# Attention scores in two row halves with the mask's bias as a bf16 product, and a reordered opening

### Which function is being tuned?

```python
query = layernorm(x) @ w_q.T          # (32, 56, 512): 32 heads of 16
key, value = ctx @ w_k.T, ctx @ w_v.T # (32, 1500, 128): 8 groups of 16
scores = einsum('bghnd,bgsd->bghns', query, key) / 4
scores = where(mask, scores, finfo.min)
out = einsum('bghns,bgsd->bghnd', softmax(scores), value) @ w_out.T
x = x + tanh(g_xattn) * out
# then x + tanh(g_ffn) * (top-2 gated sum of three experts, w1/act/w2, on layernorm(x))
```

### Which lines change?

The scores are formed for two batches at a time. Each product contracts the 64 rows of one half of the key groups, alternately from the upper and the lower half of the rows, and each half writes a bank of its own; the mask's bias is added by a second product of 56 rows in bf16 (an identity against the bias), accumulated in the same bank. QT and KB lose their slot for the halves and are written by one instruction each; their clearing by memset goes. DVE and ACT work on a bank that now holds one half of the groups of two batches. In the opening, ACT turns the context before it rounds the second pair of Wq's slots, and issues w1's load earlier; DVE takes the norm's statistics of the second duo after the norm of Wo; Pool swaps two small steps. In the first turn, ACT rounds the last two slots of Wo between the exponentials, DVE does all scores and then all sums, scales the fourth batch's probabilities itself, takes the attention's norm earlier, splits Wo earlier, and writes the next keys last. The diff, without declarations of semaphores and the general branch:

```diff
+        head_ident = sb("head_ident", [P, U], BF16)
...
+        own_sel = sb("own_sel", [P, S])
...
-        KB = sb("KB", [P, NB, NG, WIN])
+        KB = sb("KB", [P, NB, S, WIN])
+        key_bias = sb("key_bias", [P, WIN], BF16)
...
-        QT = sb("QT", [P, NB, J, HG, NQ])
+        QT = sb("QT", [P, NB, HG, NQ])
...
-        def other(j):
+        def masked(j):
...
-            return slice(HALF * (1 - j), HALF * (1 - j) + NQ)
+            return slice(HALF * j, HALF * j + NQ)
+
+        def pair_scores(rows, i):
+
+            return rows.rearrange("p b (h j s) k -> p (b h) j (s k)", h=HP, j=J)[:, :, i % J, :]
...
+            made(g.tensor_tensor(own_sel[:], group_sel[:, 0:S], group_sel[:, S:NG], ALU.add))
...
-            norm_one(1)
...
+            norm_one(1)
...
-                    for b in range(NB):
+                    for b in range(NB - 1 if turn.kind == "first" else NB):
...
-            sca.wait_ge(slots_cleared, 1)
...
-                r = other(j)
-                a.activation(QT[r, :, j, :, :], ident[r, r].unsqueeze(1).unsqueeze(1).broadcast_to([NQ, NB, HG, NQ]),
-                             ACT.Copy)
+                r = masked(j)
+                a.activation(head_ident[r, :].rearrange("p (a q) -> p a q", a=2),
+                             ident[r, r].unsqueeze(1).broadcast_to([NQ, 2, NQ]), ACT.Copy)
...
-                def exps(b):
-                    taken(sca, turn, f"S{b}")
-                    a.activation(probs[:, b], probs[:, b], ACT.Exp).then_inc(probs_ready, 1)
+                def exps(i):
+                    taken(sca, turn, f"S{i}")
+                    b = i // J * J
+                    at = pair_scores(probs[:, b:b + 2], i)
+                    a.activation(at, at, ACT.Exp).then_inc(probs_ready, 1)
...
-                    for j in range(J):
-                        last = a.activation(QT[own(j), :, j, 2 * i:2 * i + 2, :].rearrange("p b c q -> p c b q"),
-                                            bank[BANK[f"Q{i}"]][own(j), 0:4 * U].rearrange("p (c b q) -> p c b q", c=2, b=NB),
-                                            ACT.Copy, scale=un_q[own(j), 0:1])
-                    last.then_inc(free, 1)
+                    a.activation(QT[:, :, 2 * i:2 * i + 2, :].rearrange("p b c q -> p c b q"),
+                                 bank[BANK[f"Q{i}"]][:, 0:4 * U].rearrange("p (c b q) -> p c b q", c=2, b=NB),
+                                 ACT.Copy, scale=un_q[:, 0:1]).then_inc(free, 1)
...
-                    round_weights(WQ + 2, WO, 1)
+                    sca.dma_start(w_slots[:, W1 + AHEAD:W2 + AHEAD, :], w1).then_inc(w1_loaded, 16)
...
-                    sca.dma_start(w_slots[:, W1 + AHEAD:W2 + AHEAD, :], w1).then_inc(w1_loaded, 16)
+                    round_weights(WQ + 2, WO, 1)
...
-                    normalise(1)
-                    round_weights(WO + 2, W1, 2)
...
-                if turn.this:
+                if turn.kind == "first":
...
+                    round_weights(WO + 2, WO + 3, 2)
...
-                if turn.kind == "first":
+                    round_weights(WO + 3, W1, 2)
+                    exps(2)
+                    exps(3)
...
+                    normalise(1)
+                elif turn.this:
+                    exps(0)
+                    exps(1)
...
-                if turn.this:
+                if turn.this and turn.kind != "first":
...
-            v.memset(KB[:], 0.0)
-            v.memset(QT[:], 0.0).then_inc(slots_cleared, 1)
-            dve.wait_ge(slots_cleared, 1)
...
-            def take_bias(dst, first_key):
+            def take_bias(dst, first_key, j=0):
...
-                for j in range(J):
-                    r = other(j)
-                    last = v.tensor_scalar(dst[r, :, S * j:S * (j + 1), :],
-                                           mask_sb[r, bass.ds(first_key, WIN)].unsqueeze(1).unsqueeze(1)
-                                           .broadcast_to([NQ, NB, S, WIN]), row_any_halves[r, 0:1], BIG, ALU.subtract, ALU.mult)
-                return last
+                r = masked(j)
+                return v.tensor_scalar(dst[r], mask_sb[r, bass.ds(first_key, WIN)], row_any_halves[r, 0:1], BIG,
+                                       ALU.subtract, ALU.mult)
...
-            dve.wait_ge(slots_cleared, 1)
-            take_bias(KB, start).then_inc(bias_ready, 1)
+            take_bias(key_bias, start, 0)
+            take_bias(key_bias, start, 1).then_inc(bias_ready, 1)
...
-                def scores(b):
-                    src = bank[b][0:U, :].rearrange("p (t k) -> p t k", k=WIN)
-                    free = full(dve, turn, f"S{b}")
-                    v.tensor_reduce(top[:, b, :], src, AX.X, ALU.max).then_inc(top_ready, 1)
-                    dve.wait_ge(top_ready, NB * D + b + 1)
-                    v.tensor_tensor(probs[:, b], src, top[:, b, :].unsqueeze(2).broadcast_to([U, HP * J * S, WIN]),
-                                    ALU.subtract).then_inc(free, 1)
+                def scores(i):
+                    src = bank[BANK[f"S{i}"]][0:U, :].rearrange("p (t k) -> p t k", k=WIN)
+                    free = full(dve, turn, f"S{i}")
+                    v.tensor_reduce(top[:, i, :], src, AX.X, ALU.max).then_inc(top_ready, 1)
+                    dve.wait_ge(top_ready, NB * D + i + 1)
+                    b = i // J * J
+                    v.tensor_tensor(pair_scores(probs[:, b:b + 2], i).rearrange("p t (s k) -> p t s k", k=WIN),
+                                    src.rearrange("p (t s) k -> p t s k", s=S),
+                                    top[:, i, :].rearrange("p (t s) -> p t s", s=S).unsqueeze(3)
+                                    .broadcast_to([U, 2 * HP, S, WIN]), ALU.subtract).then_inc(free, 1)
...
+                    dve.wait_ge(probs_ready, NB * D + 2 * u + 2)
...
-                        dve.wait_ge(probs_ready, NB * D + b + 1)
...
-                    spread_keys(KB, bank[BANK["KV"]]).then_inc(free, 1)
+                    v.tensor_tensor(KB[:], bank[BANK["KV"]][:, 0:P].rearrange("p (b k) -> p b k", b=NB).unsqueeze(2)
+                                    .broadcast_to([P, NB, S, WIN]),
+                                    own_sel[:].unsqueeze(1).unsqueeze(3).broadcast_to([P, NB, S, WIN]),
+                                    ALU.mult).then_inc(free, 1)
...
-                    next_stats(1)
...
+                    next_stats(1)
...
-                    if turn.kind == "first":
-                        invert_sums(0)
...
-                    if turn.kind != "first":
-                        invert_sums(0)
+                    invert_sums(0)
...
+                    dve.wait_ge(sums_inverted, 2)
+                    v.tensor_tensor(probs[:, 3], probs[:, 3], sum_rec[:, 3, :].unsqueeze(2).broadcast_to([U, HP * J * S, WIN]),
+                                    ALU.mult).then_inc(fourth_scaled, 1)
+                    if not turn.general:
+                        attention_norm()
...
-                if turn.next and turn.kind != "lead":
+                if turn.kind == "first":
+                    split_weights(WO + 2, W1)
+                if turn.kind == "mid" or turn.kind == "first" and turn.general:
...
-                    attention_norm()
+                    if turn.kind != "first" or turn.general:
+                        attention_norm()
...
-                    split_weights(WO + 2, W1)
...
+                    if not turn.general:
+                        next_keys()
...
-            def score_item(dst, keys, b):
+            def window_scores(dst, i):
+
+                for b in range(i, i + 2):
+                    for hp in range(HP):
+                        c = ((b - i) * HP + hp) * P
+                        for j in range(J):
+                            t.matmul(dst[j][0:U, c:c + P], QT[own(j), b, 2 * hp:2 * hp + 2, :].rearrange("p c q -> p (c q)"),
+                                     KB[own(j), b], start=True, stop=False)
+                        last = [t.matmul(dst[j][0:U, c:c + P], head_ident[masked(j), :],
+                                         key_bias[masked(j), :].unsqueeze(1).broadcast_to([NQ, S, WIN]), start=False, stop=True)
+                                for j in range(J)]
+                return last
+
...
-                def do_scores(b):
-                    done(f"S{b}", score_item(item(f"S{b}"), KB, b))
+                def do_scores(i):
+                    dst = [item(f"S{i + j}") for j in range(J)]
+                    for j, ins in enumerate(window_scores(dst, i)):
+                        done(f"S{i + j}", ins)
...
-                    pe.wait_ge(probs_scaled, NB * D + b + 1)
+                    if turn.kind == "first" and b == NB - 1:
+                        pe.wait_ge(fourth_scaled, 1)
+                    else:
+                        pe.wait_ge(probs_scaled, NB * D + b + (turn.kind == "first"))
...
-                if turn.this:
-                    do_scores(1)
...
-                    do_scores(3)
...
```

(36 more changed lines are left out.)

### Where does the old version spend its time?

One profiled execution on the slowest core, in us unless ns is written; L12 is line 12 of the kernel. 1 busy time (PEld: TensorE's weight loads), 2 busy tenths in 40 slices (PEclk: granted clock), 3 DMA queues, 4 the chain that ended last, 5 costly groups with the idle time before them and its releaser, 6 DMA issues.

```text
span 453.6 us, 9254 instructions
## 1 busy us (share of the span) xinstructions
PE 428.3 (94%) x3437; PEld 352.5 (78%) x3437; DVE 326.0 (72%) x821; ACT 241.1 (53%) x470; POOL 188.3 (42%) x276
## 2 busy tenths in 40 slices
PE   1788899999999999999999999999999999999996
PEld 1677699875899669976899669985899669966963
DVE  6657969799877659485776659485776759495693
ACT  4574667990677234950577334950577326723620
POOL 7413224005850557123850557124850547057250
PEclk9889999999999999999999999999999999999999
DMA  8788111100031003100031003100020002000101
GB/s 281 231 320 247 41 42 25 44 5 0 1 107 47 1 1 105 45 5 1 13 93 48 3 1 106 44 6 0 4 80 6 3 1 82 1 0 1 43 1 46
DMA packets 19674, 24.16 MB, mean 53 GB/s; under 512 B 12120, under 2 KB 12344, under 8 KB 19112
## 3 DMA queue, kind: packets, MB, share of 16 engines
q1 hardware_dynamic: 19192, 17.22, 14.1%
q10 hardware_dynamic: 432, 6.30, 3.6%
HBM read 19.31 MB, written 3.67 MB: 51 GB/s over the span
## 4 chain that ended last, share of the span: by engine, by line
PE 82%; DVE 9%; ACT 4%; issue 2%; POOL 1%; DMA 1%; DVEq 0%; ACTq 0%
PE bank L1490 21%; PE bank L1492 21%; PE bank L1491 21%; PE bank L1499 6%; PE bank L1469 3%; PE bank L1520 2%; PE bank L1506 2%; DVE w_slots L958 2%; PE bank L1478 2%; PE bank L1526 1%; PE bank L1484 1%; ACT w_slots L695 1%; DMA x_sb<-x 1%; PE bank L1704 1%; ACT PT L752 1%
## 5 line engine op out<-in xcount | busy, mean ns | idle before, releaser
L1490 PE MATMUL bank<-hT,w_slots 128*128 128x224 f16 x384 | 99.5, 259 | 0.0
L1492 PE MATMUL bank<-hT,w_slots 128*128 128x224 f16 x384 | 99.5, 259 | 0.0
L1491 PE MATMUL bank<-hT,w_slots 128*128 128x224 f16 x384 | 99.5, 259 | 0.0
L1490 PE MATMUL bank<-w_slots,act 128*112 128x512 f16 x192 | 73.0, 380 | 0.0
L1492 PE MATMUL bank<-w_slots,act 128*112 128x512 f16 x192 | 72.8, 379 | 0.0
L1491 PE MATMUL bank<-w_slots,act 128*112 128x512 f16 x192 | 72.8, 379 | 0.0
L626 POOL TENSOR_TENSOR b_sum<-b_sb,coef 112x512 f32<-112x512 f32 x15 | 15.6, 1039 | 121.2 <-DVE coef L1112 121.2
L900 ACT ACTIVATE h<-x,ln_r 112x512 f32<-112x512 f32 x16 | 13.0, 813 | 95.4 <-POOL ln_r L663 95.4
L639 POOL TENSOR_TENSOR probs<-probs,sum_rec 112x512 f32<-112x512 f32 x32 | 32.6, 1048 | 39.8 <-DVE sum_rec L1078 39.8
L724 ACT ACTIVATE act_t<-bank,b_sb,un_up 128x224 f32<-128x224 f32 x64 | 30.9, 535 | 19.5 <-PE bank L1492 19.4
L632 POOL TENSOR_TENSOR b_sum<-b_sum,b_part 112x512 f32<-112x512 f32 x30 | 40.2, 1339 | 2.4
(11 more groups left out here) (225 smaller groups left out, 1000.5 us busy)
## 6 DMA issues: line engine op xcount, KB each, us to landing
w_slots<-w ACTq DMA_DIRECT2D x2, 3072.0 KB, 11.2
x_sb<-x SPq DMA_DIRECT2D x8, 448.0 KB, 3.7
xr<-x SPq DMA_DIRECT2D x8, 448.0 KB, 5.5
out<-y SPq DMA_DIRECT2D x7, 448.0 KB, 3.3
ctx_sb<-ctx_rows SPq DMA_DIRECT2D x32, 64.0 KB, 3.5
VB<-v_sb SPq DMA_DIRECT2D x128, 4.0 KB, 1.8
w_slots<-wq SPq DMA_DIRECT2D x1, 1024.0 KB, 6.4
w_slots<-wo SPq DMA_DIRECT2D x1, 1024.0 KB, 8.9
```

The lines of the kernel that those rows point to most:

```text
L1490: t.matmul(dst, left(0), right(0), start=i == 0, stop=False)
L1491: t.matmul(dst, left(0), right(1), start=False, stop=False)
L1492: last = t.matmul(dst, left(1), right(0), start=False, stop=i == len(pairs) - 1)
```

### How long did it take before?

| | |
|---|---|
| median of 3 runs | 455.23 us |
| the profiled execution's own time, its span | 455.32 us, 453.6 us |
| PE busy | 428.3 us (94%) |
| PE weight loads busy | 352.5 us (78%) |
| DVE busy | 326.0 us (72%) |
| ACT busy | 241.1 us (53%) |
| Pool busy | 188.3 us (42%) |
| chain that ended last | PE 82%, DVE 9%, ACT 4% |

### Faster or slower?

Change in run time: -0.96%.

The changed kernel takes 450.5 us (median of 4 runs, 450.33 to 450.56) beside 455.27 us before (median of 4): ratio 0.9904, 95% interval 0.9884 to 0.9923, so 4.8 us faster. Six more runs gave 450.55 us (ratio 0.9897, 0.9876 to 0.9917). The profiled execution took 450.33 us, its span 448.6 us against 453.6.

A forecast was written before the change was run, and what follows sets the result against it. The prediction took PE to bound the steady turns, busy for all 50.00 us from 156 to 206 us. It summed 455.2 - 7 - 3.5 = 444.7 us, said 445, 8 in 10 between 440 and 452.

The forecast's parts named there:

- the 7 us: In the seven duos after the first, shorter scores save 1.0 us a duo, 7 us in all.
- PE alone counts in the steady turns: From 156 to 206 us PE is busy all 50.00 us; shorter QT and KB copies are worth nothing there.
- Row halves overlap as column halves do: In a duo's scores, row halves overlap like the output products' column halves (1.76 times as fast): 3.50 to about 2.0 us.
- The bias adds 0.5 us a duo: In each duo's scores, 16 bf16 bias products add 0.9 us one after the other, about 0.5 overlapped.
- So a duo saves 1.0 us: In each duo's turn, shorter float32 scores with the added bias products save 1.0 us.
- Opening and first turn give 3.5 us: Overlapped first scores (about 2 us), QT's copy (about 0.6 us earlier) and a shorter chain, part hidden by DVE: 3.5 us together.
- the 5.38 us: Cost of the first duo's scores before, late after the second QT copy; overlap was to save about 2 us there.
- The KB copy and Wo's split leave the chain: Before the first output product, the KB copy (0.69 us and its twin) and Wo's split leave the chain.
- The strongest way to slower: Row halves don't overlap, bias adds 7 us over 8 duos, the opening gives back 3: 459 us; chance of slower 0.09.

### Why was the prediction wrong?

The forecast was 445 us, from 7 us in the turns after the first duo's and 3.5 us in opening and first turn; 450.5 us came, inside the range of 440 to 452 but with less than half of the forecast gain of 10.2 us. The direction was right; the 7 us were the miss, for 1.5 us came there (0.6 in the second duo's turn, 1.5 in five steady turns, 0.6 lost in the last duo's turn and the tail).

**The main cause** of the measured 4.8 us has three parts. The turns after the first duo's give 1.5 us, 0.30 in each steady turn, because alternating row halves shorten the scores by 0.65 us while the neighbours of each half-array stretch grow by 0.33. The first output product of the first duo starts 3.5 us earlier (45.44 us, not 48.98), and some 1.6 us of that is TensorE's clock: the kernel before has two stretches at 1.2 GHz in its profile, and without them it takes 453.7 us, not 455.3. The rest, about 1.8 us, comes from the shorter first scores and the new order together; their shares were not separated.

- *PE alone counts in the steady turns.* Held: shorter copies of QT and KB moved nothing there. But the slack behind it was thin. With the bias product left out PE had 0.72 us less a turn, and half of it went into waits for the probabilities. In the last duo the changed kernel met that itself and lost 0.4 us, since DVE's first bank of scores is complete 0.55 us later after the stretch begins (1.42 and not 0.87 us); PE waited 0.6 us longer for the probabilities and 0.4 us for the low part of the rows' transposes, more than the 0.5 us saved. The Trainium skill, "TensorEngine Tiling (Array Packing)", section "PSUM Bottleneck", says that tiling speeds up TensorE but not the copying out of PSUM, which may then become the limit. These waits, and the 0.37 us a turn without the bias product, agree.
- *Row halves overlap as column halves do, so that the float32 products fall from 3.50 to 2.0 us.* Held nearly: 2.12 us a duo without the bias product. With one half's products after the other's the kernel took 462.55 us, 12 us more, with 1.88 us more a steady turn. Each half also writes its own bank, and whether the rows or the banks matter was not separated. The Trainium skill, "TensorE: Matmul & The Clock Gate", section "The mechanism", says that a weight load is pulled ahead of running products when its row group does not conflict with theirs, so that they overlap. The runs with and without alternation agree: two products with their bias come every 0.32 us alternating, and one does otherwise.
- *The bias adds 0.5 us a duo.* It adds 0.72: without it the scores take 2.12 us, not 2.84.
- *So a duo saves 1.0 us.* This is the step that failed. The scores with their bias take 2.84 us, not 2.5, and so save 0.65; and the sum left out their neighbours: the context's transposes, the rows' transposes and the keys take 0.09, 0.15 and 0.09 us longer, full-array products beside half-array ones. With the scores cut into four stretches a turn, not two, the kernel took 453.84 us, 0.69 us more in each of 5 turns, 0.34 us for each further stretch; without the bf16 products the neighbours stayed as long. With all scores in one stretch they took 2.69 us, not 2.84. Net 0.3 us a turn, a third of the forecast.
- *Opening and first turn give 3.5 us.* The traces show 3.5 us, but by luck, since about 1.6 us of it is the clock, which the forecast did not reckon with. From start to start the first duo's scores took 5.22 us before and 2.70 after; at full clock the old ones take 3.49, so 1.7 us of the 2.5 that they lost was a stretch at 1.2 GHz, which the changed kernel's profiles don't show. Had the forecast compared the 5.38 us with the 3.50 of the next duo, it would have seen that. A fall cost 1.66 us where it fell on the query products of an otherwise equal opening.
- *The KB copy and Wo's split leave the chain.* Half right. The KB copies are gone from it (0.68 and 0.69 us before), but Wo's split still stands on it with 1.42 us, and DVE's scores and sums fill it from 30.02 to 38.51 us.
- *Opening and first turn, part by part.* The forecast priced them together. The new score products on the old order gave 1.0 us in all and the new order on the old products 0.1 us, against 4.8 together. At full clock (granted 0.999 or more) the comparison is cleaner: 453.7 us before, 454.2 with the new order alone, 450.5 with both, so the order alone loses 0.4 us and both gain 3.2. With the new scores alone no execution was at full clock, so what they give by themselves stays open. The other 1.5 us of the 4.8 are what the kernel before usually loses to the clock. The changed kernel lost as much in one execution of ten, but other kernels with the same opening up to the first scores had halved-clock stretches in 10 of 12 executions on one other chip and in 5 of 14 on a third. That the new order and the new products together are what keeps the clock up is thus not shown.
- *The strongest way to slower, no overlap of row halves.* It did not come; the run without alternation shows what it would have cost: 462.55 us.

### What carries over to other kernels?

Alternate products of at most 64 rows between the two halves of the array and write a bank for each: here two products with their bias took 0.32 us, as one did without alternation. Gather them in few stretches, since each further stretch cost 0.34 us here, in itself and its full-array neighbours; but move them only together with the engines that read the results, or their order turns the gain into waits. Before counting on a stretch of PE in an opening, compare it with the same work in a steady turn: a clock at half rate shows as the difference. And compare two kernels by executions with the same granted clock: 4.8 us between the medians was 3.2 us at full clock.

### What did the runs show of the hardware?

- A stretch of half-array products lengthens its full-array neighbours, and without the bf16 products as much: 0.33 us a turn for two stretches. Each further stretch cost 0.34 us in all.
- Half-array float32 products of 128 columns, alternating, came at 66 ns an instruction (16 in 1.06 us) against 109 ns for full-array ones: 1.65 times as fast, with edges.
- The same opening had a stretch of TensorE at 1.2 GHz in the profiles of two kernels (granted clock 0.5 from 24 to 26 us) and none in those of four. With the fall PE had waited 2.25 us up to 22.4 us; the changed kernel's profile has the same wait (2.24 us) without a fall. In the kernel before the second fall followed 2.06 us in which PE waited for the QT copy; with the scores alone changed, a fall at about 43 us followed a wait of 3.18 us for the probabilities.
